# Routing of a top-2 mixture layer: the low one-hot class laid out by slot in 16 bits, row products on ScalarE, first gathers that read the slot table in place, and the scores' cast placed behind the first turn

### What does this kernel compute?

```python
def _L0_ffn_ref(input, Wg, W1, b1, W2, b2):
    logits = jnp.einsum('bsd,de->bse', input, Wg)
    probs = jax.nn.softmax(logits, axis=-1)
    top_vals, top_idx = jax.lax.top_k(probs, TOP_K)          # TOP_K = 2, E = 8
    top_vals = top_vals / jnp.sum(top_vals, axis=-1, keepdims=True)
    onehot = jax.nn.one_hot(top_idx, E, dtype=input.dtype)
    mask = jnp.sum(onehot, axis=2)
    scores = jnp.sum(onehot * top_vals[..., None], axis=2)
    xm = input[None] * jnp.moveaxis(mask, -1, 0)[..., None]
    h = jax.nn.relu(jnp.einsum('ebsd,edh->ebsh', xm, W1) + b1[:, None, None, :])
    y = jnp.einsum('ebsh,ehd->ebsd', h, W2) + b2[:, None, None, :]
    return jnp.sum(y * jnp.moveaxis(scores, -1, 0)[..., None], axis=0)

x = x + _L0_xattn_ref(_layernorm(x, axis=-1), ...)
x = x + _L0_attn_ref(_layernorm(x, axis=-1), ...)
x = x + _L0_ffn_ref(_layernorm(x, axis=-1), ...)
```

### Which lines change?

The low one-hot class is laid out `[partition, row, slot]` instead of `[partition, slot, row]` and compared in 16 bits with a constant that GpSimd writes ahead (`low_const`); the slot's low part is cast to 16 bits for it. TensorE therefore reads its weights from it with a step of 16 elements. The product of the high class with the token's row goes from VectorE to ScalarE. The two pad operations move ahead of the wait for the ranks. The first two gathers take their offsets from `slot_token` itself, and the third gather stands ahead of the first scores' wait. The scores' cast on TensorE goes behind the first turn, and VectorE's first `take_x` ahead of its wait for that cast.

```diff
--- before.py
+++ after.py
@@ -224,6 +224,8 @@
         earlier = chosen_sums[3][:, PAD - 1:, :]
         before_bf = small("before_bf", [P, P], BF16)
         rank_sb = route("rank_sb", [P, NT + 1, E])
+        low_const = place("low_const", [P, P, 2 * NT], BF16, BIG + 40 * K)
+        slot_lo_bf = small("slot_lo_bf", [P, 2 * NT], BF16)
         count_i = route("count_i", [P, E], I32)
         tiles_of = route("tiles_of", [P, E])
         tiles_end = route("tiles_end", [P, E])
@@ -233,7 +235,7 @@
         slot_f = route("slot_f", [P, 2, NT])
         slot_hi = route("slot_hi", [P, 2 * NT], I32)
         slot_lo = route("slot_lo", [P, 2 * NT], I32)
-        lo_hot = route("lo_hot", [P, 2 * NT, P], BF16)
+        lo_hot = route("lo_hot", [P, P, 2 * NT], BF16)
 
         cast_token = route("cast_token", [P, 2 * NT, 3, TC], BF16)
         pad_row = route("pad_row", [P, 2])
@@ -244,7 +246,6 @@
         token_row = route("token_row", [P, 1])
         slot_parts = route("slot_parts", [P, 3 * TC])
         slot_row = route("slot_row", [P, TC])
-        iota128 = route("iota128", [P, P])
         iota_tc = route("iota_tc", [P, TC])
         down8 = route("down8", [P, E])
         tile_cmp = route("tile_cmp", [P, TC, E])
@@ -319,6 +320,7 @@
         route_consts, gap2_ready, gap2_exp, ranks_asked, ranked, casts_ready, cast_done, tables_ready, routed = (
             sem(n) for n in ("route_consts", "gap2_ready", "gap2_exp", "ranks_asked", "ranked", "casts_ready",
                              "cast_done", "tables_ready", "routed"))
+        hi_cast, rows_cast, low_cast = sem("hi_cast"), sem("rows_cast"), sem("low_cast")
         scores_asked, scores_cast, scored = sem("scores_asked"), sem("scores_cast"), sem("scored")
         raw_loaded, hi_split, lo_split = sem("raw_loaded"), sem("hi_split"), sem("lo_split")
         raw_loaded = [raw_loaded, sem("raw_loaded1")]
@@ -619,17 +621,21 @@
             pool.memset(down8[:], 0.0).then_inc(route_consts, 1)
             pool.iota(token_tile[:], [[0, 2], [1, NT]], base=0, channel_multiplier=0, **exact).then_inc(route_consts, 1)
             pool.iota(token_row[:], [[1, 1]], base=0, channel_multiplier=1, **exact).then_inc(route_consts, 1)
-            pool.iota(iota128[:], [[1, P]], base=0, channel_multiplier=0, **exact).then_inc(route_consts, 1)
             pool.iota(iota_tc[:], [[1, TC]], base=0, channel_multiplier=0, **exact).then_inc(route_consts, 1)
             pool.wait_ge(route_consts, 1)
             pool.iota(down8[:], [[-1, E]], base=E, channel_multiplier=0, **exact).then_inc(route_consts, 1)
 
-            def gather(t, r, first=False):
-
-                if not first:
-                    pool.wait_ge(xg_turned, t - 1)
+            def first_gather(t):
+
+                pool.indirect_dma_start(out=x_gath[:, t, :], out_offset=None, in_=x3_dram,
+                                        in_offset=bass.IndirectOffsetOnAxis(ap=slot_token[:, t:t + 1].bitcast(U32), axis=0)
+                                        ).then_inc(gathered[t], 16)
+
+            def gather(t, r):
+
+                pool.wait_ge(xg_turned, t - 1)
                 pool.tensor_copy(gather_at[r][:], slot_token[:, bass.ds(t, 1)]).then_inc(picked, 1)
-                pool.wait_ge(picked, t + 1)
+                pool.wait_ge(picked, t - 1)
                 pool.nop(nofuse=True)
                 pool.indirect_dma_start(out=x_gath[:, r, :], out_offset=None, in_=x3_dram,
                                         in_offset=bass.IndirectOffsetOnAxis(ap=gather_at[r][:].bitcast(U32), axis=0)
@@ -653,16 +659,17 @@
                                         in_=y_sb[:, r, :], in_offset=None, bounds_check=T - 1, oob_is_err=False,
                                         compute_op=ALU.add).then_inc(y_stored[r], 16)
 
-            pool.wait_ge(routed, 1)
+            pool.iota(low_const[:], [[1, P], [0, 2 * NT]], base=0, channel_multiplier=0, **exact).then_inc(low_cast, 1)
             pool.wait_ge(x2_stored, 16 * (NT + 1))
             for r in range(2):
                 pool.wait_ge(x3_stored[r], 16 * NT // 2)
-            gather(0, 0, True)
-            gather(1, 1, True)
+            pool.wait_ge(routed, 1)
+            first_gather(0)
+            first_gather(1)
+            gather(2, 0)
             pool.wait_ge(scored, 1)
             pick_score(0, 0, True)
             pick_score(1, 1, True)
-            gather(2, 0)
             gather(3, 1)
             pick_score(2, 0)
             add_rows(0, 0, True)
@@ -953,6 +960,10 @@
             act.wait_ge(gap2_ready, 1)
             act.activation(exp_gap[:], exp_gap[:], ACT.Exp).then_inc(gap2_exp, 1)
 
+            act.wait_ge(hi_cast, 1)
+            act.activation(cast_token[:, :, 2, :], cast_token[:, :, 0, :], ACT.Copy,
+                           scale=token_row[:, 0:1]).then_inc(rows_cast, 1)
+
             def take_x(t, r):
                 act.wait_ge(xg_turned, t + 1)
                 act.activation(xT_hi[:].rearrange("p k t -> p (k t)"), banks[5], ACT.Copy).then_inc(xT_hi_ready, 1)
@@ -1311,7 +1322,7 @@
             for sums in chosen_sums:
                 own.step(dve.memset(sums[:, 0:PAD, :], 0.0))
             dve.wait_ge(gated, NT)
-            dve.wait_ge(route_consts, 6)
+            dve.wait_ge(route_consts, 5)
             own.then(dve.tensor_copy(logit[:].rearrange("p i e -> p (i e)"), banks[5][:, 0:NT * E]))
 
             def over_e(row):
@@ -1341,6 +1352,9 @@
             own.then(dve.reciprocal(score[:, 0, :], denom[:]))
             own.then(dve.tensor_tensor(score[:, 1, :], score[:, 0, :], exp_gap[:], ALU.mult))
 
+            own.step(dve.tensor_scalar(pad_row[:, 0:1], token_row[:], float(T), None, ALU.add))
+            own.step(dve.tensor_scalar(pad_row[:, 1:2], token_row[:], -1.0, float(-T), ALU.mult, ALU.add))
+
             dve.wait_ge(ranked, 1)
             own.then(dve.tensor_copy(rank_sb[:].rearrange("p i e -> p (i e)"), banks[7][:, 0:(NT + 1) * E]))
             own.then(dve.tensor_scalar(count_i[:], rank_sb[:, NT, :], float(P - 1), None, ALU.add))
@@ -1351,8 +1365,6 @@
             own.then(dve.scalar_tensor_tensor(slot_all[:], slot_base[:].unsqueeze(1).to_broadcast([P, NT, E]), float(P),
                                               rank_sb[:, 0:NT, :], ALU.mult, ALU.add))
 
-            own.step(dve.tensor_scalar(pad_row[:, 0:1], token_row[:], float(T), None, ALU.add))
-            own.step(dve.tensor_scalar(pad_row[:, 1:2], token_row[:], -1.0, float(-T), ALU.mult, ALU.add))
             for c in range(2):
                 own.step(dve.tensor_tensor(slot_pick[:, c], slot_all[:], pick[:, c], ALU.mult))
             own.join()
@@ -1361,14 +1373,17 @@
             own.step(dve.tensor_scalar(slot_hi[:], slot_u[:], 7, None, ALU.arith_shift_right))
             own.step(dve.tensor_scalar(slot_lo[:], slot_u[:], P - 1, None, ALU.bitwise_and))
             own.join()
-            own.step(dve.tensor_tensor(cast_token[:, :, 0, :], slot_hi[:].unsqueeze(2).to_broadcast([P, 2 * NT, TC]),
-                                       iota_tc[:].unsqueeze(1).to_broadcast([P, 2 * NT, TC]), ALU.is_equal))
-            own.then(dve.tensor_tensor(lo_hot[:], slot_lo[:].unsqueeze(2).to_broadcast([P, 2 * NT, P]),
-                                       iota128[:].unsqueeze(1).to_broadcast([P, 2 * NT, P]), ALU.is_equal))
+            own.step(dve.tensor_copy(slot_lo_bf[:], slot_lo[:]))
+            dve.tensor_tensor(cast_token[:, :, 0, :], slot_hi[:].unsqueeze(2).to_broadcast([P, 2 * NT, TC]),
+                              iota_tc[:].unsqueeze(1).to_broadcast([P, 2 * NT, TC]), ALU.is_equal).then_inc(hi_cast, 1)
+            own.join()
+            dve.wait_ge(low_cast, 1)
+            own.step(dve.tensor_tensor(lo_hot[:], slot_lo_bf[:].unsqueeze(1).to_broadcast([P, P, 2 * NT]), low_const[:],
+                                       ALU.is_equal))
+            dve.wait_ge(hi_cast, 1)
             own.step(dve.tensor_tensor(cast_token[:, :, 1, :], cast_token[:, :, 0, :],
                                        token_tile[:].rearrange("p c i -> p (c i)").unsqueeze(2).to_broadcast([P, 2 * NT, TC]),
                                        ALU.mult))
-            own.step(dve.tensor_scalar(cast_token[:, :, 2, :], cast_token[:, :, 0, :], token_row[:, 0:1], None, ALU.mult))
             own.join()
             dve.sem_inc(casts_ready, 1)
 
@@ -1392,6 +1407,11 @@
             own.then(dve.tensor_scalar(tile_after[:], tile_e[0:1, :], 2.0, float(E - 1), ALU.add, ALU.min))
             dve.sem_inc(tables_ready, 1)
 
+            def take_x(t):
+                dve.wait_ge(xT_hi_ready, t + 1)
+                dve.tensor_tensor(xT_lo[:].rearrange("p k t -> p (k t)"), banks[5],
+                                  xT_hi[:].rearrange("p k t -> p (k t)").bitcast(F32), ALU.subtract).then_inc(xT_lo_ready, 1)
+
             left = score[:].rearrange("p c i -> p (c i)")
             for n in range(3):
                 own.then(dve.tensor_copy(score_part[n][:], left))
```

(14 more changed lines are left out.)

### Where does the old version spend its time?

One profiled execution on the slowest core, in us unless ns is written; L12 is line 12 of the kernel. 1 busy time (PEld: TensorE's weight loads), 2 busy tenths in 40 slices (PEclk: granted clock), 3 DMA queues, 4 the chain that ended last, 5 costly groups with the idle time before them and its releaser, 6 DMA issues.

```text
span 524.1 us, 10085 instructions
## 1 busy us (share of the span) xinstructions
PE 458.1 (87%) x3130; PEld 360.0 (69%) x3131; DVE 324.1 (62%) x462; ACT 203.4 (39%) x242; POOL 169.6 (32%) x213
## 2 busy tenths in 40 slices
PE   3489989999989999986159999999999999999971
PEld 3376648778755555876047888878888888887860
DVE  5736995874756777767856666666336666375320
ACT  3738873101115554432034444444115553342210
POOL 4999692000001222232030353323223545222111
PEclk9789999999999999997559999999999999999996
DMA  8970003000000000385156888797847697588421
GB/s 288 404 278 2 0 9 152 1 1 0 2 1 3 3 1 3 116 292 179 75 162 209 277 252 293 236 309 232 248 100 217 235 300 244 173 216 273 146 46 13
DMA packets 32715, 78.51 MB, mean 150 GB/s; under 512 B 5152, under 2 KB 5152, under 8 KB 32672
## 3 DMA queue, kind: packets, MB, share of 16 engines
q1 hardware_dynamic: 27392, 68.19, 37.5%
q0 software_dynamic: 4336, 9.44, 9.0%
q10 hardware_dynamic: 944, 0.33, 0.2%
HBM read 69.29 MB, written 9.44 MB: 150 GB/s over the span
## 4 chain that ended last, share of the span: by engine, by line
PE 57%; DVE 14%; ACT 10%; POOL 6%; issue 5%; DMA 5%; SPq 2%; DVEq 0%; ACTq 0%; POOLq 0%
PE bank L1810 15%; PE head_banks L1828 15%; ACT probsT L930 6%; DVE neg_max L1245 4%; DVE w_lo L1270 4%; PE head_banks L1659 3%; PE head_banks L1685 3%; PE bank L1645 3%; POOL oh_hi L577 3%; DMA w_raw<-in_L_ffn_W_dram 3%; PE bank L1634 2%; PE head_banks L1840 2%; ACT w_hi L941 2%; PE bank L1541 2%; PE bank L1757 2%
## 5 line engine op out<-in xcount | busy, mean ns | idle before, releaser
L1270 DVE TENSOR_TENSOR w_lo<-w_raw,w_hi 128x2048 f32 (+1 forms) x32 | 72.7, 2291 | 20.7 <-ACT w_hi L941 20.6
L941 ACT ACTIVATE w_hi<-w_raw 128x2048 f32 (+1 forms) x32 | 60.5, 1911 | 11.8 <-DMA w_raw<-in_L_ffn_W_dram 7.6
L1810 PE MATMUL bank<-w_hi,xT_hi 128*128 (+1 forms) x152 | 61.8, 407 | 2.5 <-DVE xT_lo L1413 1.4
L1828 PE MATMUL head_banks<-w_hi,hT_hi 128*128 x152 | 61.0, 401 | 3.1 <-DVE hT_lo L1427 3.1
L1810 PE MATMUL bank<-w_lo,xT_hi 128*128 (+1 forms) x152 | 59.8, 393 | 0.0
L1828 PE MATMUL head_banks<-w_hi,hT_lo 128*128 x152 | 59.4, 391 | 0.0
L1828 PE MATMUL head_banks<-w_lo,hT_hi 128*128 x152 | 59.3, 390 | 0.0
L612 POOL TENSOR_TENSOR oT_lo<-o_f,oT_hi 128x256 fp32r<-128x256 f32 x16 | 11.7, 730 | 119.1 <-DVE oT_hi L1282 119.1
L1245 DVE TENSOR_REDUCE neg_max<-head_banks 128x8 f32<-128x2048 f32 x16 | 36.7, 2292 | 19.4 <-PE head_banks L1659 19.4
L1810 PE MATMUL bank<-w_hi,xT_lo 128*128 (+1 forms) x152 | 47.4, 393 | 0.0
L1427 DVE SCALAR_TENSOR_TENSOR hT_lo<-head_banks,hT_hi 128x512 fp32r<-128x512 f32 x38 | 24.5, 687 | 33.4 <-ACT hT_hi L963 33.4
(11 more groups left out here) (264 smaller groups left out, 964.5 us busy)
## 6 DMA issues: line engine op xcount, KB each, us to landing
w_raw<-in_L_ffn_W_dram SPq DMA_DIRECT2D x34, 1024.0 KB, 5.8
b_row<-in_L_ffn_b_dram SPq DMA_DIRECT2D x20, 512.0 KB, 5.1
b_row<-in_L_ffn_b_dram SPq DMA_DIRECT2D x20, 256.0 KB, 4.7
ctx_sb<-in_ctx_dram SPq DMA_DIRECT2D x2, 2048.0 KB, 14.7
wq_raw<-in_L_attn_w_qkv_dram SPq DMA_DIRECT2D x4, 768.0 KB, 16.8
out_dram<-x_res SPq DMA_DIRECT2D x8, 256.0 KB, 5.0
x_rows<-x SPq DMA_DIRECT2D x8, 256.0 KB, 2.9
x_res<-in_x_dram SPq DMA_DIRECT2D x7, 256.0 KB, 8.0
```

Source lines behind the costliest of these rows:

```text
L941: act.activation(w_hi[:, bass.ds(base + q * QCOLS, QCOLS)], w_raw[:, q % 2, :], ACT.Copy).then_inc(hi_split, 1)
L1270: dve.tensor_tensor(w_lo[:, bass.ds(base + q * QCOLS, QCOLS)], w_raw[:, q % 2, :], w_hi[:, bass.ds(base + q * QCOLS, QCOLS)].bitcast(F32), ...
L1810: last = pe.matmul(banks[a], x_part[:, k, :], w[:, bass.ds(s + k * H + a * 512, 512)], start=(k == 0 and x_part is xT_hi and w is w_hi), s ...
L1828: last = pe.matmul(banks[4], h_part[:, k, :], w[:, bass.ds(s + DC * H + k * D, D)], start=(k == 0 and h_part is hT_hi and w is w_hi), stop ...
```

### How fast was the old version?

| | before |
|---|---|
| median of three runs (lowest, highest) | 528.0 us (527.19, 529.5) |
| profiled execution: its own time, its span | 526.19 us, 524.1 us |
| TensorE busy, whole span | 458.1 us (87%) |
| 250 to 262 us: busy TensorE, VectorE, ScalarE, GpSimd | 1.43, 10.23, 0.21, 0.19 us of 12; granted TensorE clock 0.50 |
| 262 to 272 us: busy TensorE, VectorE | 4.03, 4.15 us of 10; granted clock 0.50 |
| 272 to 282 us: busy TensorE, VectorE | 8.85, 7.31 us of 10; granted clock 0.93 |
| 300 to 510 us: busy TensorE, VectorE | 205.83, 116.41 us of 210; granted clock 1.00 |
| first gather, from its issue to the first turn's release | 262.47 us, 5.16 us |
| first turn (4 fp32 transposes) | 267.68 us, 1.13 us |
| a later tile's 24 matmuls of the first product (from 292.64 us) | 5.46 us |

### What was predicted before the run?

Bound by one serial chain (VectorE's routing, token cast, first gather, first turn). Savings of 1.5 us plus 0.6 us for an earlier clock rise make 2.1 us, giving 525.8 us, between 523.6 and 528.0 us.

### What happened to the run time?

New time over old: 0.9952, so close to no change.

The changed kernel takes 524.66 us (median of 22 runs, 522.42 to 528.06) against 527.59 us for the kernel before (22 runs, 524.42 to 530.59). The ratio of the two times is 0.9952, with a 95% interval from 0.9934 to 0.9969, which is 2.5 us less (1.6 to 3.5 us). The profiled executions do not show that difference at their ends: 526.3 us (span 524.4 us) after and 526.19 us (span 524.1 us) before. So the two traces are compared stretch by stretch, from the copy of the logits (247.86 us before, 248.15 us after) to the first product.

The account below looks back on a forecast made before the run.

Parts of the forecast that it names:

- The stretch is one serial chain, and what it loses moves the end one for one: VectorE's routing, token cast, first gather, first turn: nothing else needed runs there, so chain savings move the end almost one for one.
- The low class saves 1.0 us: In VectorE's routing: 2.21 us for 2048 columns falls to an estimated 1.2 us in the 16-bit form, 1.0 us saved.
- The row product hides on ScalarE: In the routing: moving it takes 0.24 us off VectorE, and on ScalarE it hides under the low class.
- the pad operations only change places: In the routing: moving the pad operations was claimed only to change their place, with no saving counted.
- The first gather loses its copy and 0.1 to 0.2 us behind it: Ahead of the first gather: its copy of 0.20 us goes, and perhaps 0.1 to 0.2 of the 0.91 us behind it.
- What the gather takes was left at 5.16 us: First gather, issue to first turn: the forecast counted no saving in the landing itself.
- Filling TensorE's wait with the scores' cast may raise the clock sooner, counted at 0.6 us: At the first product: TensorE working without a gap might raise its clock earlier, up to 1.2 us, half counted.
- The strongest way to be slower, weights read at a step of 16 elements: In both TensorE casts: 4.5 us each instead of 1.1, about 533 us; chance of slower by over 0.5%: 0.05.

### Why was the prediction right in sum, and what was wrong in its terms?

The main cause of the measured gain of 2.5 us (ratio 0.9952, 0.9934 to 0.9969) is that the first product of the expert tiles starts 3.0 us earlier, counted from the copy of the logits. Half of it, 1.5 us, is the first gather, which lands in 3.6 us instead of 5.2 us because the first bias load, a larger transfer on another queue, is issued 1.25 us behind it instead of 0.95 us. The other half is a routing that is 1.3 us shorter and an issue that is 0.2 us earlier.

- *The stretch is one serial chain, and what it loses moves the end one for one.* This held in one test and not in another. With the low class written five times over, the first product came 5.13 us later than in the changed kernel and the time rose by about 6.0 us (ratios to before 0.9952 and 1.0065). A part given back behind the first product, as the weights' loads might have done, would have shown as a smaller rise. The loads move along because ScalarE splits the next weights only behind the first turn: that split starts 3.03 us earlier in the changed kernel. But in the kernel before with only the first two gathers reading in place, the first product came 1.17 us earlier and the time did not fall (ratios 1.0025, 0.9997 to 1.0053, and 1.0001, 0.9982 to 1.0020).
- *The low class saves 1.0 us.* It held: 2.29 us became 1.22 us, and with the old form put back the first product came 1.00 us later. In the new form both sources and the result have 16 bits and an innermost step of one; type and layout were changed together, so no run separates them. The page VectorE: DVE Perf Modes of the Trainium skill (section What auto-detection actually checks) says that the engine goes at twice the rate when every tensor is 16-bit with a step of one or minus one, and that a two-source operation gets no further than that; the trace agrees, since the three operations that prepare the scores' cast, 384 columns all in 16 bits but with one source at an innermost step of zero, stayed at 0.55 us in both kernels.
- *The row product hides on ScalarE, and the pad operations only change places.* Both held: ScalarE took 0.61 us under the low class, and from the logits' copy to the slot's low part it was 7.57 us in both kernels.
- *The first gather loses its copy and 0.1 to 0.2 us behind it.* The issue came only 0.22 us earlier, a little below the 0.3 to 0.4 us forecast: the wait of about 0.9 us ahead of it stands between a semaphore and an indirect DMA as well as behind a copy.
- *What the gather takes was left at 5.16 us.* This is the step that failed, by omission: the landing was put in unchanged, and it fell by 1.5 us. The bias load on another queue follows the routing's tables, and it had started 0.95 us after the gather's issue, before GpSimd's instruction of 1.25 us was over. With the copy gone it starts 1.25 us after it, and the gather lands in 3.6 us. The landing went with that lead in every run: 0.84 and 0.95 us gave 5.5 and 5.2 us, and 1.24 and 1.25 us gave 3.6 to 3.7 us. With the bias loads held back until the gather had landed, the kernel before, copy and all, had a landing of 3.7 us and took 2.1 us less (0.3 to 3.9 us). With the copies put back into the changed kernel the landing was 5.5 us and no gain could be told (ratio 1.0001, 0.9971 to 1.0032); with the copies and the bias loads held, landing 3.6 us and ratio 0.9949 (0.9921 to 0.9977). Why some 0.3 us of lead decide stays open. The page DMA: Bandwidth & Descriptors of the Trainium skill (section Queues, rings and completion order) says that each DMA engine takes turns, packet by packet, among the queues that have work for it; that fits, but no trace here shows the turns themselves.
- *Filling TensorE's wait with the scores' cast may raise the clock sooner, counted at 0.6 us.* In the profiled executions of the kernels before and after this term did not come: from its start to the addition of its bias the first product took 7.36 us, before 7.28 us. Over all ten the five with the wait filled took 6.86 to 7.80 us (mean 7.26 us) and the five without 7.28 to 8.35 us (mean 7.79 us). The means lean the way of the forecast by 0.5 us, but the two overlap, so the term is neither shown nor refuted. In the two shortest of the ten (6.86 and 6.88 us) VectorE was still at the weights when TensorE had ended, so a higher clock there gained nothing more for the addition. The ceiling of 1.2 us that the forecast halved is not worked out from the two products it compared, 7.25 and 5.46 us, which lie 1.79 us apart. What the new order is worth is another thing: with the short landing, the cast ahead of the turn would have made the turn wait, and putting it there moved the first product 0.66 us later.
- *The strongest way to be slower, weights read at a step of 16 elements.* It cost 0.08 us: the cast of 16 matmuls took 1.23 us instead of 1.15 us on the chain.

So the forecast of 525.8 us (its terms came to 2.1 us, from 528.0 us) came near the measured 524.66 us, but it left out a term of 1.5 us and rested on one of 0.6 us that the two traces did not show. Half of the gain at the first product was not in its sum; that the number came so near is in part luck.

What stays open: the in-place gathers alone brought the first product 1.17 us forward in the kernel before, and yet the time was no lower (ratios 1.0025, 0.9997 to 1.0053, and 1.0001, 0.9982 to 1.0020). In both of its profiled executions TensorE had the low clock in the output projection, ahead of the routing, which costs 1.6 us (the 12 matmuls of one row block took 4.43 us with it, 2.83 us without) and would hide that gain. It was in the changed kernel's profiled execution as well, and not in that of the kernel before: four of the six profiled executions with in-place reads have it, none of the four with the copies. That it is bound to the program was not shown. The single parts of about 1 us (the low class, the order of the scores' cast) were seen in the traces; their effect on the time lies within the spread of the runs.

### What carries over to other kernels?

When a transfer that is waited for is issued close to a larger one that isn't, look at the gap between the two issues and not only at the durations: here 0.3 us of lead was worth 1.5 us. A held or later issue of the transfer that can wait is the direct remedy; with it alone the old kernel gained 2.1 us (0.3 to 3.9 us) of the 2.5 us that the whole change brought. An earlier start is not yet a shorter time, though: the old kernel with nothing but the same lead had the same short landing and no gain that the times show. And when the forecast agrees with the time, still compare the two traces by stretches from a common event, since terms that are left out and terms that do not come can cancel.

### What did the runs show of the hardware that was not expected?

- An indirect DMA of 256 KB from GpSimd landed in 3.6 to 3.7 us when the 512 KB bias load from SyncE started 1.24 us or more after its issue, and in 5.2 to 5.5 us when that load started 0.84 to 0.95 us after it; nothing was seen in between.
- TensorE fell to the lower clock (1.2 GHz, granted 0.50 from 227 to 229 us) for about 3 us in the midst of the output projection in four of ten profiled executions, though its program up to there is the same in all ten: matmuls of 512 columns then took 0.63 us instead of 0.39 us.
- Writing the constant of 2048 16-bit columns took GpSimd 2.46 us. As it lay in its wait for the routing, it cost nothing:

```profile
242.91 2.46 POOL L662 IOTA low_const<- 128x2048 bf16 x1
```
